# A graph network's node phase: side work between the q/K/V copies, other order of copies and stores

## The edit

The two bf16 parts of the source numbers are made on GpSimd ahead of everything, and the own distances of batches 0 and 1 by TensorE and ScalarE before the transposes, as two new jobs ("own"). The first half's transposed blocks are copied before VectorE and ScalarE finish the second half's norm. Two of three q/K/V copies are ScalarE's. Between the copies ScalarE splits x into pieces (which get a tensor of their own, so that they need not wait for the stores of K/V), VectorE subtracts them and makes one-hots. K/V and the first half of q are stored first, the second half of q last; two of the distance rows are loaded early instead of four. The loads of the second phase's edge features move behind the first edge phase, as do two GpSimd additions and a multiplication. TensorE starts with the picks, after five warming products, and expands the first group's q behind them. Cut to its core:

```diff
-WARM_UPS = {"xnT": 2, "last sums": 1, "den": 1, "recT": 1, "xn2T": 2, "last sums 1": 1, "z1": 1}
+WARM_UPS = {"xnT": 3, "picks": 5, "last sums": 1, "den": 1, "recT": 1, "xn2T": 2, "last sums 1": 1, "z1": 1}
...
+JOBS = {"own": [(half, HALVES[half]) for half in range(2)], "xnT": TBLOCKS, "qkv": QBLOCKS, "den": blocks_of(NT), "recT": TBLOCKS, "attn": TBLOCKS, "xn2T": TBLOCKS,
...
-ORDER = [("xnT", 0, "AV"), ("qkv", 0, "AV"), ("xnT", 1, "AV"), ("qkv", 1, "AV"),
+ORDER = [("own", 0, "A"), ("own", 1, "A"), ("xnT", 0, "AV"), ("qkv", 0, "AAV"), ("xnT", 1, "AV"), ("qkv", 1, "AVA"),
...
-        h_pieces = kv_sb[:, :, :].bitcast(BF16)[:, :, 0:PIECES3 * D].rearrange("p t (k d) -> p t k d", d=D)
+        h_pieces = sb("h_pieces", [NP, NT, PIECES3, D], BF16)
...
+            sp.dma_start(src_i, srcg[:, :, :].rearrange("g p j -> g (p j)")).then_inc(src_landed, 16)
             sp.dma_start(dst_rows[:, :, :], dstrow[:, :, :]).then_inc(dst_rows_landed, 16)
+            for b in range(RING):
+                sp.dma_start(idx[b][:, :], srcg[b]).then_inc(idx_landed[b], 16)
             sp.dma_start(dstT_i[:, :], dstT[:, :]).then_inc(dst_landed, 16)
             sp.dma_start(base_i[:, :], dstT[0:1, :].partition_broadcast(P)).then_inc(dst_landed, 16)
-            sp.dma_start(src_i, srcg[:, :, :].rearrange("g p j -> g (p j)")).then_inc(src_landed, 16)
-            for b in range(RING):
-                sp.dma_start(idx[b][:, :], srcg[b]).then_inc(idx_landed[b], 16)
-                for j in range(G):
-                    sp.dma_start(ea[b][j * EC:(j + 1) * EC, :], eaT[b, 0:EC, j, :]).then_inc(ea_landed[b], 16)
+            sp.wait_ge(consts_made, 1)
+            sp.dma_start(q_table[N:N + P, :], zeros[:, :]).then_inc(q_stored, 16)
...
                 by_nodes(sp, dram_nodes(kv_table, ts), sbuf_nodes(kv_sb, ts), kv_stored, ts)
                 if piece == 0:
+                    by_nodes(sp, dram_nodes(q_table, ts), sbuf_nodes(q_sb, ts), q_stored, ts)
                     sp.wait_ge(rel_stored, 16)
-                    load_rows(range(RING // 2))
-            by_nodes(sp, dram_nodes(q_table, range(NT)), sbuf_nodes(q_sb, range(NT)), q_stored, range(NT))
-            sp.wait_ge(consts_made, 1)
-            sp.dma_start(q_table[N:N + P, :], zeros[:, :]).then_inc(q_stored, 16)
-            load_rows(range(RING // 2, RING))
+                    load_rows(range(2))
+            by_nodes(sp, dram_nodes(q_table, HALVES[1]), sbuf_nodes(q_sb, HALVES[1]), q_stored, HALVES[1])
...
             for b in range(RING):
                 load_windows(b, b, lambda: None)
+                load_rows(range(b + 2, min(b + 3, RING)))
...
+                for j in range(G):
+                    sp.dma_start(ea[b][j * EC:(j + 1) * EC, :], eaT[b, 0:EC, j, :]).then_inc(ea_landed[b], 16)
...
+            pool.wait_ge(src_landed, 16)
+            src_own = src_i.rearrange("g (p j) -> g j p", j=G)[:, POOLED, :]
+            nc.gpsimd.tensor_copy(src_f, src_own).then_inc(src_parts_made, 1)
+            pool.wait_ge(src_parts_made, 1)
+            nc.gpsimd.tensor_copy(src_parts[:, 0, :], src_f).then_inc(src_parts_made, 1)
+            pool.wait_ge(src_parts_made, 2)
+            nc.gpsimd.tensor_tensor(src_parts[:, 1, :], src_f, src_parts[:, 0, :], ALU.subtract
+                                    ).then_inc(src_parts_made, 1)
+            pool.wait_ge(src_parts_made, 3)
             nc.gpsimd.memset(acc[0:D, :], 0.0).then_inc(acc_cleared, 1)
             pool.wait_ge(acc_cleared, 1)
             nc.gpsimd.memset(acc[D:VD, :], DEN_EPS).then_inc(acc_cleared, 1)
             pool.wait_ge(acc_cleared, 2)
             pool.wait_ge(weights_landed, 16 * WEIGHT_DMAS)
-            for half, ts in enumerate(HALVES):
-
-                pool.wait_ge(centred, norm_events(0, half))
-                nc.gpsimd.tensor_tensor(sbuf_nodes(x_sb, ts), sbuf_nodes(x_sb, ts),
-                                        rows_sb[0:NP, 0:1, :].to_broadcast([NP, len(ts), D]),
-                                        ALU.add).then_inc(x_biased, 1)
 
...
+            pool.wait_ge(kv_stored, 16 * node_dmas(PIECES))
+            rounds(pool, gather_kv)
...
-            pool.wait_ge(kv_stored, 16 * node_dmas(PIECES))
-            rounds(pool, gather_kv)
+            pool.wait_ge(h_scaled, 1)
+            for half, ts in enumerate(HALVES):
+
+                pool.wait_ge(centred, norm_events(0, half))
+                if half:
+                    pool.wait_ge(x_biased, half)
+                nc.gpsimd.tensor_tensor(sbuf_nodes(x_sb, ts), sbuf_nodes(x_sb, ts),
+                                        rows_sb[0:NP, 0:1, :].to_broadcast([NP, len(ts), D]),
+                                        ALU.add).then_inc(x_biased, 1)
...
+            def own_sources(batch, target):
+
+                for i, a in enumerate(OWN0):
+                    for k in range(2):
+                        last = nc.tensor.matmul(target[:, i * P:(i + 1) * P],
+                                                ident_b[0:GROUPS, bass.ds(batch * BATCH + a, 1)
+                                                        ].to_broadcast([GROUPS, NP]),
+                                                src_parts[:, k, :], start=(k == 0), stop=(k == 1))
+                return last
+
             pe.wait_ge(consts_made, 1)
 
-            pe.wait_ge(squared, norm_events(1, 0))
+            pe.wait_ge(src_parts_made, 3)
+            for k in range(2):
+                own_sources(k, bank_of("own", k)[0:NP, 0:len(OWN0) * P]).then_inc(bank_filled, 1)
...
+                    pe.wait_ge(distance_own_made, batch - 2)
+                own_sources(batch, src_rows_own).then_inc(src_rows_own_made, 1)
...
                 if first:
-                    expand(0, 0, True)
-                    pe.wait_ge(src_parts_made, 1)
-                    for n in range(3):
-                        repeat_own(n, n == 0)
                     for b in range(-3, 0):
                         pick(0, b + 4, True, False)
+                        if b == -3:
+                            repeat_own(2, True)
                         if b >= -1:
                             project(0, b + 2, True, False)
                         if b >= -2:
                             turn(0, b + 3, True, False)
+                    expand(0, 0, True)
+                    pe.wait_ge(windows_made, 3)
                 for b in range(RING):
                     group = r * RING + b
                     if b + 1 < RING:
...
 
 
             emptied(last_of("qkv", 1))
-            pe.wait_ge(windows_made, 3)
+            keep_warm(WARM_UPS["picks"])
...
+            def own_distance(k):
+
+                bank = filled("own", k)
+                nc.scalar.activation(away_own[k], bank[0:NP, 0:len(OWN0) * P], ACT.Identity,
+                                     bias=minus_first[0:NP, :]).then_inc(emptied_act, 1)
+
+            def split_x(k, half):
+
+                if k:
+                    act.wait_ge(xleft_made, (PIECES3 - 1) * half + k)
+                ts = HALVES[half]
+                nc.scalar.activation(h_pieces[:, ts.start:ts.stop, k, :], sbuf_nodes(cen, ts), ACT.Copy
+                                     ).then_inc(xpiece_made, 1)
+
             act.wait_ge(variance_ready, norm_events(0, 0))
             squares(1, 0)
             deviations(1, 0)
-            squares(1, 1)
-            deviations(1, 1)
-            deviations(0, 0)
-            deviations(0, 1)
+            for k in range(2):
+                own_distance(k)
             act.wait_ge(weights_landed, 16 * WEIGHT_DMAS)
             for half in range(2):
-                for k, (ts,) in jobs_of("xnT", half, "A"):
+                for n, (k, (ts,)) in enumerate(jobs_of("xnT", half, "A")):
                     scaled_transpose("xnT", k, ts, 0, 1)
-                for k, (ts,) in jobs_of("qkv", half, "A"):
+                    if half == 0 and n == 0:
+                        squares(1, 1)
+                if half == 0:
+                    deviations(1, 1)
+                for n, (k, (ts,)) in enumerate(jobs_of("qkv", half, "A")):
                     bank = filled("qkv", k)
                     view = bank[0:NP, 0:len(ts) * 3 * D].rearrange("p (t c) -> p t c", c=3 * D)
                     nc.scalar.activation(sbuf_nodes(q_sb, ts), view[:, :, 0:D], ACT.Copy, scale=HD ** -0.5)
                     nc.scalar.activation(sbuf_nodes(kv_sb, ts), view[:, :, D:3 * D], ACT.Copy
                                          ).then_inc(emptied_act, 1)
+                    if n < PIECES3:
+                        split_x(n, half)
 
             def make_spread(r, b, first):
 
...
                     make_spread(0, 0, True)
-                    act.wait_ge(kv_stored, 16 * node_dmas(PIECES))
-                    for half in range(2):
-                        split_x(0, half)
-                    for n in range(2):
-                        make_distance_own(n, n, True)
-                    for k in range(1, PIECES3):
```

(114 more changed lines are left out.)

28 lines of the change are left out of this document (5 added, 23 removed).

## What the kernel has to compute

```python
# x (3125, 64); 53125 edges sorted by dst; 4 heads of 16
h = relu(layernorm(x))
xn = layernorm(h) * ln1_g + ln1_b
Q, K, V = xn @ w_q, xn @ w_k, xn @ w_v
a_exp = exp((Q[dst] * K[src]).sum(-1) / sqrt(16))      # per edge and head
denom = segment_sum(a_exp, dst)                        # here Q is indexed by src, dst as row, col
out = segment_sum(V[..] * a_exp / denom, row)
h1 = h + out @ w_o;  h1 = h1 + ff(layernorm(h1))       # ff: 64 -> 256 -> 64, relu
x = x + h1
# second layer: relu(h[src] + edge_attr @ We.T + be), summed by dst, a two-layer MLP, and the residual
```

## The kernel as it stood

| what | value |
|---|---|
| time, median of 3 | 957.67 us (957.35 to 958.9) |
| the profiled execution: time, span | 961.05 us, 959.2 us |
| busy share of the span: PE, DVE, ACT, POOL | 91%, 82%, 56%, 68% |
| granted clock 0 to 20, 20 to 45, 45 to 62 us | 1.00, 0.56, 0.50 |
| granted clock 62 to 100, 100 to 400 us | 0.89, 1.00 |
| PE busy in 20 to 45, 45 to 62 us | 17.8 us, 4.4 us |
| DMA share 30 to 40, 40 to 50 us | 0.53, 0.66 |
| line 972, splits of x (ACT), two | 1.63 us |
| line 1291, what the split leaves (DVE), two | 1.89 us |
| GpSimd lines 525 and 546 | 4.5 us (two), 3.3 us |

### One profiled run, no edit

How to read it: one execution, slowest core, us unless ns; L and a number is a source line. 1 busy time by engine, 2 the same in 40 slices (tenths; PEclk the granted TensorE clock), 3 DMA queues, 4 the chain that set the end, 5 groups by cost and what they waited for, 6 DMA issues and landing times.

```text
span 959.2 us, 31372 instructions
## 1 busy us (share of the span) xinstructions
PE 875.9 (91%) x8553; PEld 778.9 (81%) x8554; DVE 783.7 (82%) x2588; ACT 534.1 (56%) x1415; POOL 655.3 (68%) x679
## 2 busy tenths in 40 slices
PE   3659999999999999999999299999999999999988
PEld 2548999999999999999777288888777787777764
DVE  8457988889898888888666789999999999998861
ACT  4225655656565556565424566666666665666651
POOL 9177777777777777777520477777777777777750
PEclk9559999999999999999979599999999999999997
DMA  5544555554555555454200122222222222222211
GB/s 107 152 109 109 120 116 122 120 120 116 127 117 122 120 119 122 114 114 106 46 1 19 29 45 49 46 46 44 44 43 46 44 44 45 43 45 45 41 23 33
DMA packets 149281, 73.65 MB, mean 77 GB/s; under 512 B 109441, under 2 KB 137553, under 8 KB 149241
## 3 DMA queue, kind: packets, MB, share of 16 engines
q1 hardware_dynamic: 127961, 40.37, 19.1%
q0 software_dynamic: 21280, 32.80, 15.5%
HBM read 68.91 MB, written 4.14 MB: 76 GB/s over the span
## 4 chain that ended last, share of the span: by engine, by line
PE 43%; POOL 28%; issue 12%; DVE 11%; ACT 2%; DMA 2%; DVEq 1%; POOLq 1%; SPq 0%; ACTq 0%
POOL kv L531 28%; PE ps_spare L688 13%; PE ps_sum L755 7%; PE ps_edge L646 7%; DVE acc L1517 2%; PE ps_edge L843 2%; PE ps_sum L661 2%; DVE ff_space L1462 2%; PE ps_spare L717 2%; DVE columns L1462 1%; PE ps_spare L705 1%; DVEq L1508 1%; PE ps_spare L622 1%; PE ps_node L670 1%; PE ps_node L622 1%
## 5 line engine op out<-in xcount | busy, mean ns | idle before, releaser
L531 POOL DMA_INDIRECT kv<-kv_table,idx x338 | 327.2, 968 | 122.4 <-issue 94.2
L531 POOL DMA_INDIRECT kv<-h_table,idx x312 | 298.4, 956 | 125.5 <-issue 93.9
L843 PE MATMUL ps_edge<-kv_sb,ff_space 125*128 125x192 bf16 x1300 | 118.3, 249 | 17.6 <-ACT kv_sb L1104 10.7
L843 PEld LDWEIGHTS ps_edge<-kv_sb,ff_space 125*128 125x128 bf16 x1300 | 109.8, 99 | 29.0 <-issue 11.7
L1123 ACT ACTIVATE apart<-iota_w,minus_rel 128x128 bf16<-128x128 f32 x416 | 131.3, 386 | 0.0
L1517 DVE TENSOR_TENSOR acc<-acc,ps_sum 64x128 f32 x416 | 118.7, 285 | 14.7 <-PE ps_sum L867 1.3
L843 PE MATMUL ps_edge<-kv_sb,columns 125*128 125x192 bf16 x1300 | 115.9, 246 | 7.2 <-DVE columns L1462 7.2
L843 PEld LDWEIGHTS ps_edge<-kv_sb,columns 125*128 125x128 bf16 x1300 | 108.0, 98 | 17.5 <-DVE columns L1462 11.7
L1147 ACT ACTIVATE vals<-prod 128x256 f32<-128x256 f32 x104 | 43.3, 416 | 134.1 <-DVE prod L1551 134.1
L646 PE MATMUL ps_edge<-qwin,spread 128*128 128x64 f32 x832 | 106.4, 272 | 12.4 <-DMA qwin<-q_table 12.1
L646 PEld LDWEIGHTS ps_edge<-qwin,spread 128*128 128x128 f32 x832 | 102.4, 194 | 13.5 <-issue 12.6
(11 more groups left out here) (243 smaller groups left out, 1450.7 us busy)
## 6 DMA issues: line engine op xcount, KB each, us to landing
drow<-rel_table SPq DMA_DIRECT2D x104, 128.0 KB
qwin<-q_table SPq DMA_DIRECT2D x416, 32.0 KB
ea<-in_eaT SPq DMA_DIRECT2D x416, 16.0 KB
kv<-kv_table,idx POOLq DMA_INDIRECT x338
kv<-h_table,idx POOLq DMA_INDIRECT x312
idx<-in_srcg SPq DMA_DIRECT2D x208, 2.0 KB
out<-h_sb SPq DMA_DIRECT2D x6, 125.0 KB
kv_table<-kv_sb SPq DMA_DIRECT2D x1, 728.0 KB
```

Of the source, the lines that this page charges most:

```text
L531: pool.indirect_dma_start(out=kv[b][:, j, 0:width], out_offset=None, in_=table, in_offset=bass.IndirectOffsetOnAxis(ap=idx[b][:, j:j + 1], ...
L843: last = nc.tensor.matmul(bank[:, 0:PIECES3 * D], hot[b // BATCH][:, t, (b % BATCH) * P:(b % BATCH + 1) * P], h_pieces[:, t, :, :].rearran ...
```

## Measured

The edit cost 0.6% of the run time.

| kernel | median us | range | runs |
|---|---|---|---|
| before | 958.9 | 957.35 to 960.39 | 5 |
| changed | 964.82 | 963.74 to 966.4 | 5 |

The ratio is 1.006, with a 95% interval of 1.0044 to 1.0076: the change made the kernel slower by 0.4% to 0.8%. The profiled execution of the changed kernel has a span of 962.2 us, against 959.2 before. The traced execution of the kernel before (961.05 us) lay above that kernel's median, so the two traces show a smaller difference than the medians, 3.0 us against 5.9.

The account below looks back on a forecast made before the run. The prediction took GpSimd's queue of K/V gathers as the bound. From 957.7 us it took 8.5 for slot waits and 3 for the earlier start and added 0.8 for moved GpSimd work: 947 us, 8 in 10 between 940.5 and 952.5.

Parts of the forecast that it names:

- The bound: First edge phase: GpSimd's queue of 338 K/V gathers bounds the kernel; TensorE, 31.07 us a round against 32.4, only starts late.
- near 66 was forecast: Start of the picks: TensorE's first sums should come near 66 us, some 24 us after the first gather.
- the remaining 8.5 us are mostly waits for free slots: Between K/V gathers: 8.5 us of GpSimd's idle time are mostly waits for free slots; earlier picks remove nearly all.
- 94.2 put down to issue: Ahead of the K/V gathers: 94.2 us of their 122.4 us idle time are issue, counted as unavoidable.
- the 19.7 ahead of the first: Before the first K/V gather: GpSimd's wait of 19.68 us for the K/V store, part of the 122.4 us idle.
- 421.4: K/V gathers: 327.2 us busy plus 94.2 us issue, unavoidable at this pace, of 430.0 us from first start to last end.
- the sums at 82.46 us: TensorE's first sums, put 38 us after the first gather, while eight slots hold about 32 us of gathers.
- The start of the gathers: First K/V gather: near 41.5 us instead of 44.57, 3 us gained, from blocks copied sooner and a less disturbed last store.
- The danger: Between the q/K/V copies: ScalarE's splits wait for VectorE's subtractions and one-hots, and later copies wait behind them.
- forecast of 35 to 40.5 us: Last copy of q/K/V, before at 38.76 us: expected between 35 and 40.5, by whether TensorE keeps its clock.
- The moved GpSimd work: Behind the K/V gathers: two GpSimd additions moved there fall mostly into idle time; 0.8 us lost.
- The other side: Slower case, chance 0.04: stalled copies start gathers near 53 us, moved GpSimd work slows VectorE's last sums 3 us; about 961.

## Afterwards

### Why the prediction was wrong

The prediction was 947 us, from 940.5 to 952.5, faster with a chance of 0.93. The kernel became slower, 964.82 us against 958.9, and 963.43 against 960.31 us on a second chip. The main cause of the missing gain is that GpSimd's gathers already set the length of the first edge phase: one every 1.25 us without a pause from the first to the last. The change speeds up what feeds TensorE, by doing side work (the split of x into pieces, what the pieces leave, the first one-hots) between the q/K/V copies, and this side work holds up the copies, so that the start of the gathers hardly moves. The loss that every comparison of traces shows is that three instructions which the change moved to GpSimd make each of the kernel's 650 gathers 7 to 8 ns longer, which came to 3.1 to 5.2 us in all. The rest of the loss varies from one execution of the kernel before to the next.

- **The bound was named rightly, though it held narrowly.** The prediction took the K/V gathers as what bounds the kernel, and TensorE as the faster engine that only starts late. The gathers set the length of the first edge phase: 430.0 us before, 430.1 us changed. The changed kernel's first sums came 18 us earlier (57.63 us, against 75.53 before; near 66 was forecast), and this moved nothing. But the kernel before had little to spare. Its slots were free at least 2.2 us before they were needed, and TensorE, 25 us behind the gathers in the first of 13 rounds, had caught up only by the twelfth; until 370.7 us the chain of work that ended last ran mainly through TensorE. The Trainium skill, page "Perfetto Trace Analysis", section "DMA Instruction — SWDGE (GPSIMD)", says that such a row ends when the last core has written its descriptors, not when the data has moved. The trace agrees: the last K/V gather of the changed kernel, at 472.47 us, is 0.95 us long and GpSimd's next instruction starts at 473.49, while VectorE, which waits for the rows, starts at 475.64. A gather's row is GpSimd's own work, and no earlier consumer shortens it.
- **The step that failed first: "the remaining 8.5 us are mostly waits for free slots".** They were the idle time of 122.4 us, less 94.2 put down to issue, less the 19.7 ahead of the first. But GpSimd's waits list 24 for VectorE's values with 7.3 us in total and a longest of 0.3 us, and 4 for the indices with 1.2 us. Every gather behind the first has a gap of 0.30 us ahead of it, and in 28 the profile names a releaser. All 337 gaps are the pace of the engine, and the term is 0, not 8.5 us. The 94.2 us put down to issue were the same gaps: the 337 gaps are 102.7 us together, and the gathers' 430 us are all pace, not 421.4. The same mistake lay in the evidence for it: the sums at 82.46 us were taken for the first and are the second. The first stand at 75.53 us, and the slot for the ninth group was free at 75.47 us, 2.8 us before its gather.
- **The start of the gathers: 3 us forecast, 1.3 us measured.** The first gather moved from 44.57 to 43.28 us. The danger was named (splits wait for VectorE's subtractions, and copies behind them), and priced too low. TensorE stood still for 4.9 us (24.5 to 29.35 us), and its granted clock was 0.50 instead of 1.00 for the second half's products (eight took 2.76 to 2.89 us, against 1.46 in the first half). The last copy began 1.0 us earlier than before, inside the forecast of 35 to 40.5 us, and the way from its end to the first gather was 5.1 us instead of 5.4, so the store was hardly quicker, where about 3 us in all were counted on. The kernel before has no such stall, and in some executions keeps its clock: then its last copy starts at 31.57 and its first gather at 40.53 us, earlier than the changed kernel's 43.28 and 42.83. The trace on which the forecast was built was of the slow kind, so a part of its start was not the change's to win. With the side work taken out from between the copies and put behind them, the rest of the change left as it is, the last K/V copy starts at 28.29 us, the first gather at 36.13 us, and the kernel takes 958.56 us, 0.998 of the kernel before beside it, where the changed one takes 1.003 to 1.006 of it. So the side work between the copies cost the start 6.7 to 7.2 us. Of that, 4.7 to 4.9 us came through in the time (the two ran on different chips), as two of the early gathers grew to 1.80 and 4.59 us, both beside VectorE's work. The way from the last copy's end to the first gather is 5.1 to 6.1 us where the copies end after 37 us and 7.3 to 8.6 us where they end before 35, which takes back a part of every early end; why, no run shows.
- **Not foreseen: 8 ns a gather.** The median of a gather is 944 ns in all five traces of kernels that make the parts of the source numbers on VectorE, and 952 to 955 ns in all six of kernels that make them on GpSimd, as the changed one does. It is not the place of tensors in memory: with the pieces of x as a tensor of their own in the kernel before the median stayed at 944 ns, and with them allocated last in the changed kernel at 952. On one chip the kernel before had 944 ns, with only these three instructions put on GpSimd 952 ns, and the changed kernel with them on VectorE 944 ns. Whether it is their execution or their place in GpSimd's program, and why, no run shows. The price can be read in three ways. With only these three instructions moved, on one chip, the K/V gathers took 431.1 us instead of 429.3 and the h gathers 395.6 instead of 393.5, 3.9 us together. In the two pairs of the kernel before and the changed one the gathers differ by 3.1 and 4.3 us. The changed kernel with the three on VectorE had 427.6 and 393.4 us, against 430.5 and 395.6 in the changed kernel on another chip, 5.2 us together. No time shows it by itself: the kernel before took 958.14 us with the three on GpSimd and 957.17 without, in one execution each, and the changed kernel with them on VectorE took 964.4 us, as they held back its norm by about 6 us there. In the first two traces the K/V phase hid it, as fewer of its gathers took over 1 us: 45 before and 30 changed, and what these had above 0.95 us was 7.9 and 4.7 us.
- **The first gathers.** That of the changed kernel at 43.28 us took 2.35 us instead of 1.04. VectorE's second 25 one-hots, which the change puts there, run from 39.93 to 44.22 us. With the side work behind the copies a gather took 4.59 us, from 39.53 to 44.12, around the same one-hots from 39.70 to 44.00. The Trainium skill, page "SBUF — State Buffer", section "Who interferes with whom", says that GpSimd shares a pair of ports with VectorE, which VectorE takes for a whole instruction in its fast modes, `tensor_scalar` among them, while descriptors cannot be written. These rows agree with that. But in the kernel before 25 one-hots took 5.24 us, and the five gathers that started beside them 0.94 us each: there VectorE was the longer one. Nor are one-hots alone in it. The second gather took 1.57 to 1.58 us in all six traces of the kernel before and its variants, each time beside VectorE's subtraction of what a split leaves. No run took the one-hots away alone.
- **The moved GpSimd work: 0.8 us forecast, not seen.** The multiplication and the additions ran from 473.49 to 480.33 us, and GpSimd still waited 6.6 us for TensorE behind them. From the last K/V gather to the first h gather took 62.2 us before and 64.7 changed, but 62.9 us in both when both kernels were run again on one chip. This stretch varies from 62.2 to 66.1 us among all eleven traces, in kernels with and without the moved work.
- **The other side.** The way in which it was to end slower (gathers starting at 53 us, about 961 us) named the stall that came about, at far too high a price. The start, at 42.8 to 43.3 us, lies within the 40.5 to 44.6 us of the kernel before. The 961 us also rested on the 8.5 us for slots, which were not there to be won. The loss that is in every trace is that of the gathers.

How much of the loss is which differs with the traces. In the first two traces the spans differ by 3.0 us: 1.3 gained at the start, 0.2 lost in the K/V gathers, 2.5 behind them, 3.0 in the h gathers, 1.3 gained at the end (0.1 is rounding). When both kernels were run again on one chip they differ by 7.0 us: 2.3 lost at the start, 1.9 and 2.5 in the gathers, 0.4 at the end (0.1 is rounding). Only the h gathers' part is of like size in both; the start of the kernel before, early or late by its clock, makes 3.6 us of the change from 3.0 to 7.0.

### What to carry to other kernels

Before a wait is counted as time to be won, look at its longest and at its count: 24 waits of 0.3 us on an engine that leaves 0.3 us ahead of every instruction are its pace, and no wait at all. Where one engine runs through without a pause, ask of each part of a change first whether it moves that engine's start and whether it changes the length of its instructions. Ask then how far the engines behind it are from being the slower ones: here TensorE needed 11 of 13 rounds to make up its late start. Side work between the copies that feed TensorE can cost the start twice, by the stall and by a low clock behind it. Compare also the minimum and median of the instruction that sets the pace: 8 ns are nothing in one, and some 4 to 5 us over 650 of them.

### What was not expected of the hardware

- Two casts and a subtraction on GpSimd at 9.5 to 13.5 us made every later indirect gather 7 ns longer at its shortest (940 to 947 ns) and 8 ns in the median (944 to 952), up to 900 us later, in both phases and wherever the tensors lay. Which of the three does it, by running or by its place in the program, and how, is open.
- The kernel before ended its q/K/V copies at 31.9, 34.9 or 39.1 us in its three traces. TensorE's granted clock stayed at 1.00, fell to 0.50 and came back, or stayed at 0.50, while it worked through the same products. With side work between the copies TensorE stood still for 4.9 us between the halves, and its clock was 0.50 behind that, in each of four traces. As the clock also fell without such a stall, these traces do not show the stall to be what lowers it.
- VectorE's casts and bit operations stood still as long as GpSimd wrote its memsets: three that take 0.26, 0.22 and 0.37 us elsewhere ended at 12.81, 16.00 and 15.99 us, with the memsets' ends at 12.73 and 15.91. The first had started at 9.12 us, ahead of the memset at 9.53, while GpSimd still issued a load. In the kernel before the int32 subtraction of line 1257 took 3.04 us beside GpSimd's multiplication, and 0.69 us in the changed kernel, where that was gone. The Trainium skill, page "SBUF — State Buffer", section "Who interferes with whom", says that VectorE's casts and `tensor_scalar` in those modes and GpSimd shut each other out, and that an instruction of VectorE with two inputs in SBUF contends with one of GpSimd that reads SBUF, and not with one that only writes it. The cast, the bit operation and the subtraction beside the multiplication agree with that. The third of the three is a subtraction with two inputs beside a memset; it stood right behind the held-up cast, and its own share can't be told.
